# Down projection of a decoder layer: row scale on ScalarE, column scales on GpSimd instead of both on VectorE

### What does this kernel compute?

```python
def _qlinear(qx, scale_x, scale, W, idx, out_idx=None):
    Wr = W[:, idx]
    w_scale = jnp.max(jnp.abs(Wr), axis=1, keepdims=True) / FP8_MAX
    qw = _fp8(Wr / w_scale)
    y = qx * scale_x @ (qw * w_scale).T * scale
    ...
g = _qlinear(qx, sx, sc, w_gate, up_reorder_index, out_idx=down_reorder_index)
u = _qlinear(qx, sx, sc, w_up, up_reorder_index, out_idx=down_reorder_index)
t = jax.nn.silu(g) * u
qt, st, sct = _reorder_quantize_x(t, down_reorder_index)
y = _qlinear(qt, st, sct, w_down, down_reorder_index)
...
x = x + _L0_ffn_ref(...)
```

### What was edited?

`down_out` of ScalarE takes down of tiles 0 to 4 out of PSUM with the row scale, in its step n+2, ahead of the eviction of `qtT`. GpSimd multiplies `o1` by the column scales in place and then adds x2. VectorE no longer calls `scale_down` for these tiles; tiles 5 to 7 stay as they were.

```diff
+        DOWN_BY_ACT = NT - 3
...
+        o1_scaled = sem("o1_scaled")
...
             def add_output(n):
                 gp.wait_ge(o1_ready, n + 1)
+                if n < DOWN_BY_ACT:
+                    gp.tensor_tensor(o1[:, n % 2, :], o1[:, n % 2, :], wsb_d[:, :], ALU.mult).then_inc(o1_scaled, 1)
+                    gp.wait_ge(o1_scaled, n + 1)
                 gp.tensor_tensor(y_sb[:, n, :], o1[:, n % 2, :], x2_sb[:, n, :], ALU.add).then_inc(y_ready, 1)
...
+            def down_out(n):
+                act.wait_ge(down_ps, n + 1)
+                act.wait_ge(o_scale_ready, n + 1)
+                if n >= 2:
+                    act.wait_ge(y_ready, n - 1)
+                copy(o1[:, n % 2, :], bank[DOWN_BANK][:, 0:HID], scale=o_scale[:, n:n + 1]).then_inc(o1_ready, 1)
...
                 if n < NT - 1:
                     t_over_scale(n)
+                if 0 <= n - 2 < DOWN_BY_ACT:
+                    down_out(n - 2)
                 if n >= 1:
                     t_T(n - 1)
...
                 if n + 2 == SEQ:
                     scale_gate(SEQ)
-                if 2 <= n < NT - 1:
-                    scale_down(n - 2, bank[DOWN_BANK])
                 if n == 1:
                     z_scales(1)
```

### What does the profiler show before the change?

How to read it: one execution, slowest core, us unless ns; L and a number is a source line. 1 busy time by engine, 2 the same in 40 slices (tenths; PEclk the granted TensorE clock), 3 DMA queues, 4 the chain that set the end, 5 groups by cost and what they waited for, 6 DMA issues and landing times.

```text
span 113.4 us, 1671 instructions
## 1 busy us (share of the span) xinstructions
PE 86.4 (76%) x505; PEld 63.5 (56%) x505; DVE 100.0 (88%) x193; ACT 80.8 (71%) x179; POOL 60.2 (53%) x89
## 2 busy tenths in 40 slices
PE   3935999999999998999949995191893396275970
PEld 3825757468996876889727782140541254133850
DVE  0459699999999999999986998999999999999961
ACT  3137967798199959969988888975584765947750
POOL 7056895005920994778886925505409717324040
PEclk9995589999999999999999999955579959975599
DMA  2999990000000004301002200000000110102004
GB/s 79 223 388 349 261 293 3 0 6 0 0 3 0 3 2 171 135 26 46 23 23 64 81 0 0 0 0 0 0 0 0 49 46 0 46 9 81 11 3 136
DMA packets 8403, 7.26 MB, mean 64 GB/s; under 512 B 1565, under 2 KB 7786, under 8 KB 8394
## 3 DMA queue, kind: packets, MB, share of 16 engines
q1 hardware_dynamic: 7466, 6.79, 19.3%
q0 software_dynamic: 192, 0.36, 1.0%
q10 hardware_dynamic: 736, 0.00, 0.4%
HBM read 5.74 MB, written 1.42 MB: 63 GB/s over the span
## 4 chain that ended last, share of the span: by engine, by line
PE 47%; DVE 29%; issue 8%; ACT 7%; DMA 4%; POOL 1%; SPq 0%; DVEq 0%; ACTq 0%; POOLq 0%
PE psum L482 9%; PE psum L519 6%; PE psum L567 5%; PE psum L507 5%; PE psum L495 4%; DMA x_sb<-in_x_dram 4%; PE psum L461 3%; PE psum L668 3%; PE psum L621 3%; PE psum L688 3%; DVE t_sb L1209 3%; DVE qt L1241 3%; DVE area L1232 2%; DVE x_sb L1188 2%; DVE x_sb L1164 2%
## 5 line engine op out<-in xcount | busy, mean ns | idle before, releaser
L428 POOL TENSOR_TENSOR area<-area,wsb_gu 128x704 f32<-128x704 f32 (+1 forms) x9 | 13.5, 1510 | 15.2 <-DVE qt L1241 7.8
L567 PE MATMUL psum<-qguT,qxT 128*128 128x352 bf16 x64 | 15.1, 377 | 0.9 <-DVE area L1199 0.6
L621 PE MATMUL psum<-qwdT,qtT 128*128 128x256 bf16 x48 | 8.2, 323 | 5.2 <-ACT qtT L786 5.2
L397 POOL TENSOR_SCALAR wgu_sb<-wgu_sb,w_inv 128x256 f32<-128x256 f32 x11 | 7.3, 684 | 8.3 <-ACT w_big L789 8.3
L482 PE MATMUL psum<-wqkvT,z1T 128*128 128x384 f32 (+1 forms) x32 | 11.0, 504 | 0.0
L606 PE MATMUL psum<-identb,qt 128*128 128x128 bf16 x48 | 5.1, 252 | 7.4 <-DVE qt L1241 7.4
L567 PEld LDWEIGHTS psum<-qguT,qxT 128*128 128x128 bf16 x64 | 6.8, 113 | 5.8 <-DVE area L1199 1.2
L433 POOL TENSOR_TENSOR x_sb<-o,x_sb 128x256 f32<-128x256 f32 x7 | 5.7, 826 | 8.0 <-DVE o L1250 5.6
L890 ACT ACTIVATE area<-area,z_scale 128x704 f32<-128x704 f32 (+1 forms) x9 | 7.2, 811 | 3.9 <-DVE area L1199 3.8
L789 ACT ACTIVATE t_big<-t_sb,t_inv 128x704 bf16<-128x704 f32 x8 | 7.0, 881 | 3.9 <-DVE t_inv L1226 3.5
L495 PE MATMUL psum<-ident,area 128*128 128x128 f32 x80 | 9.6, 278 | 0.0
(11 more groups left out here) (133 smaller groups left out, 245.0 us busy)
## 6 DMA issues: line engine op xcount, KB each, us to landing
out_dram<-x_sb SPq DMA_DIRECT2D x8, 128.0 KB, 1.7
wd_sb<-in_L_ffn_w_down_dram SPq DMA_DIRECT2D x2, 352.0 KB, 5.7
wsb_gu<-scale_rows SPq DMA_DIRECT2D x2, 352.0 KB, 3.8
wgu_sb<-in_L_ffn_w_gate_dram SPq DMA_DIRECT2D x1, 640.0 KB, 8.0
wgu_sb<-in_L_ffn_w_up_dram SPq DMA_DIRECT2D x1, 640.0 KB, 6.0
x_sb<-in_x_dram SPq DMA_DIRECT2D x2, 256.0 KB, 3.7
x_sb<-in_x_dram SPq DMA_DIRECT2D x1, 512.0 KB, 7.0
ctx_sb<-in_ctx_dram SPq DMA_DIRECT2D x1, 512.0 KB, 8.4
```

The lines of the kernel that those rows point to most:

```text
L397: gp.tensor_scalar(wgu_sb[:, i, :], wgu_sb[:, i, :], w_inv[:, i:i + 1], 1.0, ALU.mult, ALU.mult).then_inc(w_val_ready, 1)
L428: gp.tensor_tensor(sg[:, n % 2, lo:hi], sg[:, n % 2, lo:hi], wsb_gu[:, 1, lo:hi], ALU.mult).then_inc(sg_scaled, 1)
L567: last = pe.matmul(bank[FFN_BANKS[a][k]][:, 0:FH], qxT[:, n, c, :], qguT[:, c, a, k * FH:(k + 1) * FH], start=(c == 0), stop=(c == KC - 1))
L621: last = pe.matmul(bank[b][:, 0:HID], qtT[:, n % 2, t, :], qwdT[:, t, :], start=(t == 0), stop=(t == FT - 1))
```

### What were the times without the change?

| | |
|---|---|
| median of 3 runs | 115.13 us (114.99 to 115.33) |
| the profiled execution | 115.28 us, span 113.4 us, mean granted clock 0.88 |
| VectorE (DVE) busy | 100.0 us, 88% of the span |
| ScalarE (ACT) busy | 80.8 us, 71% |
| TensorE (PE) busy | 86.4 us, 76% |
| GpSimd (POOL) busy | 60.2 us, 53% |
| PE / DVE / ACT / POOL busy, 88.9 to 93.7 | 3.84 / 4.77 / 3.16 / 2.39 us |
| the same, 93.7 to 98.5 | 2.18 / 4.76 / 3.51 / 2.39 us |
| the same, 98.5 to 102.6 | 2.50 / 4.03 / 2.54 / 1.68 us |
| the same, 102.6 to 107.0 | 3.44 / 4.26 / 3.53 / 1.16 us |

### What happened to the run time?

The edit cost 1.2% of the run time.

| | before | after |
|---|---|---|
| median | 115.41 us (114.99 to 115.97, 8 runs) | 116.72 us (116.23 to 117.91, 8 runs) |
| profiled execution | 115.28 us, span 113.4 us | 116.36 us, span 114.5 us |
| busy: DVE, ACT, POOL | 100.0, 80.8, 60.2 us | 100.6, 82.6, 64.9 us |

The ratio is 1.0122, with a 95% interval of 1.0074 to 1.0169: the changed kernel is 1.3 us slower by the medians. VectorE lost five operations, and yet its busy time rose by 0.6 us. What it waits for inside an operation counts as busy.

A forecast was written before the change was run, and what follows sets the result against it. VectorE was taken to bound the kernel from 88.9 to 102.6 us. Terms of -2.0 + 0.6 + 2.0 + 0.4 + 0.2 gave +1.2 us; with half the collisions perhaps won by VectorE, +0.5: 115.6 us, range 114.1 to 116.7.

The forecast's parts named there:

- each scaling counted at 0.40 us: VectorE, down tiles 0 to 4: each removed scaling frees about 0.40 us, five of them up to 2.0 us.
- what the copy delays: Behind ScalarE's new copy: 0.6 us for later down and up, 0.4 for tile 4's later silu, 0.2 in the tail.
- the later silu of tile 4: Later silu moves the GpSimd multiply that t_scale of tile 3 waits for: about 0.4 us lost.
- the collisions with the outputs: GpSimd's longer output work holds up VectorE: about 0.5 us each for tiles 0, 1, 2 and the last stretch, 2.0 us.
- the discount: Half of the collisions may be won by VectorE, lowering the forecast from +1.2 to +0.5 us.
- TensorE's chain near 102 us: Up matmuls ended only 0.6 us before VectorE read them; a chain 0.4 us longer takes 0.6 us off the gain.
- the tail: End of the kernel: part of the copy's delay lands there, 0.2 us.

### Why the direction was right and the size too small

Here the step of a tile is the stretch of VectorE that opens with the product of that tile (`t_sb`). `t_scale` is the scale of that product, and `sum_t` and `qt` are the two operations of the rounding, done in the same step for the tile before. A collision is a place where an operation of VectorE or of GpSimd stands still until one of the other engine ends.

**The main cause is GpSimd's extra multiply, which holds up VectorE.** With the multiply left out of the changed kernel the loss was gone (115.25 us against 115.28 of the kernel before, ratio 0.9979); with the multiply alone added to the kernel before, the kernel took 116.59 us (ratio 1.0126), as much as with the whole change (1.0122). In the trace after the change the two-value `t_scale` of VectorE grew from 0.22 to 0.37, 0.72 and 0.53 us in the steps of tiles 4, 5 and 7, and `qt` of the step of tile 4 from 0.89 to 1.30: 1.37 us together. With the multiply alone the same operations lost 1.15 us. What the traces show is that in these places one of the two engines stands still until the other's operation ends. The Trainium skill, "SBUF — State Buffer", section "Who interferes with whom", says that VectorE shares a pair of SBUF ports with GpSimd, that an instruction of VectorE in a two-port mode contends with GpSimd, and one with two inputs in SBUF contends with a GpSimd instruction that reads SBUF, and that the one that comes second waits for the whole of the other. The trace agrees: at 96.32 the add of GpSimd starts, at 96.35 `t_scale`, and they end at 97.05 and 97.07. And `t_sb` of 93.83, which has one input in PSUM and one in SBUF, kept its 0.89 us beside GpSimd's operation of 93.87. The trace does not agree on the order at 84.90, where the record of `t_scale` starts 0.01 us before that of GpSimd and `t_scale` is still the one that waits; there the measurement decides. That the wait is for the ports is the account of the Trainium skill; the runs show only whose end it lasts to.

**The copy and the freed VectorE time nearly cancel.** The copy alone, put on ScalarE in the kernel before, cost 0.6 us (115.92 us, ratio 1.0055); the scaling left out altogether gained 0.7 us (114.61 us, ratio 0.9932). By the ratios, 1.26% for the multiply, 0.55% for the copy and -0.68% for the scaling make 1.13%, and 1.22% was measured. Each of the three has an interval of 0.3 to 0.6% to either side.

**Wrong, and the step on which the forecast failed: each scaling counted at 0.40 us.** The prediction took five times 0.40 us off VectorE, read from the distance of the scaling's start to the next one; with all five left out the kernel gained 0.7 us by the medians and 1.06 in the steps of the trace. The 0.40 held for tile 0 alone. In the other four steps the scaling stood between `qt` and a `t_sb` that waits for `qt` to have ended; with it gone, the distance from `qt` to `t_sb` fell from 1.20 to 0.93 us only, 0.27 each time. So 1.48 us came free, not 2.0, and the 0.40 of tile 0 were lost at once, because the `t_scale` of tile 3 ended with a GpSimd operation that did not come earlier. The forecast of +0.5 us was a gain of 2.0 us, 1.2 us for what the copy delays, and 1.3 us for the collisions. Measured each by itself, these were a gain of 0.7, a cost of 0.6 and a cost of 1.3 us. The gain was too large by 1.3 us, the copy too dear by half that, and the sum came out at less than half of the measured +1.3.

**Right in kind, too small: the later silu of tile 4.** It was put at 0.4 us. The copy delays ScalarE's silu by 0.35 us and so GpSimd's silu multiply with it, while VectorE arrives 0.40 us earlier: `t_scale` of tile 3 grew from 0.95 to 1.71 us. Either half alone made it 1.35 us, with the copy alone as with the scaling alone left out. So 0.35 us of the growth are the delay that the term meant, and the other 0.40 are the time of the scaling of tile 0, lost again.

**Right in size, for another reason: the collisions with the outputs.** Four of about 0.5 us were counted, 2.0 us, and 0.7 us were then taken off, on the ground that VectorE might win half of the collisions. The 1.3 us that stayed are near the 1.37 of the trace, and near the 1.3 us that the multiply alone cost (1.15 of them in these operations). But nothing in the rows bore on a half, and VectorE did not win two of the four. For the output of tile 0 nothing was added, since the multiply took the place of the add there, beside a `qt` that took 1.29 us already before; the other three cost 0.56, 0.50 and 0.31 us. That the discount had the right size is luck. How large a collision is hangs on distances that rows give, and some are near ties: in the step of tile 5 GpSimd's add came 0.03 us ahead of `t_scale`, and 0.50 us were lost.

**Near in size by luck: TensorE's chain near 102 us.** The prediction gave 0.6 us for down and up coming later behind the copy, and 0.2 for the tail. In the trace after, VectorE waited 0.75 us for up in the step of tile 6, and the tail took nothing from it. But 0.35 us of this come from a lower clock, for which the prediction had no term: the six down matmuls there took 1.18 us at a mean granted clock of 0.64, instead of 0.83 us at 0.92. With the copy alone that step was as long as before (4.10 us). With GpSimd's multiply left out and the copy kept, the wait was 0.35 us, in another step, behind down matmuls of 1.45 us; with the multiply alone and no copy it was 0.21 us, behind 1.46. So a wait for up that the copy causes without a lower clock is not shown. It is the least certain part: why the granted clock differs between these executions was not tried.

**The sum and the range.** Undiscounted, the terms added up to +1.2 us, close to the +1.36 of the trace, but by errors that cancel: against the trace the gain was 0.5 us too large and the collisions 0.6 us too large, and the `t_scale` of tile 3 0.35 us too small. The measured 116.72 us lie 0.02 above the stated range (to 116.7). That alone says little, since the median of the kernel before was 115.13 us in the 3 runs that the forecast started from and 115.41 in 8; the size of the change, +0.5 against +1.3, is what was missed.

### What carries over to other kernels?

Work taken from a bound VectorE to GpSimd is not free when GpSimd has idle time: ask which VectorE operations will stand beside the new ones, lay both engines' rows of one step on a line, and price a collision at the rest of the other's operation, however short the one that waits. Do this for operations that a trace shows in collisions: here `t_scale`, `sum_t` and `qt` were, and `t_sb` and the maximum of t were not. Price a removed operation by the distance from the instruction before it to the one after it, with the waits that it hid, and not by its own share. If the terms of the sum are worked out from rows, a discount on them needs a row as well.

### What did the runs show of the hardware that was not expected?

- A wait on the engine's own last instruction costs time on VectorE. The next instruction started 0.81 us after `qt` where it did not wait for it (the scaling, 92.52 to 93.33), and 0.93 us after it where it did (92.40 to 93.33 with the scaling left out). The kernel before has the same pair of distances in one step: the maximum `t_max` waits for `t_sb` and starts 0.92 us after it (93.72 to 94.64), and the gate scaling, which does not wait for `t_max`, 0.80 us after that (95.44). The Trainium skill, "VectorE: DVE Perf Modes", section "The DRAIN you can't avoid", has a chain of eight copies that took the same 13.88 us with a semaphore after each as with one after the last. For the operations here the two differ by 0.12 us, and the measurement decides.
- An operation of 0.22 us can be held for 1.5 us: the `t_scale` of 84.90 started 0.01 us before GpSimd's silu multiply and still ended 0.02 us after it, at 86.61.
- Two dependent operations of GpSimd leave 0.08 us between them (96.24 to 96.32). VectorE got in where it was already waiting as the first one ended (`t_scale` from 91.29 to 91.66, with `sum_t` behind it at 91.58 and the add of 91.72 then stretched to 1.32 us), and not where it came with the second (96.32 and 96.35).
